# Twenty-one products of constants on TensorE around the change from a mixture of experts to an attention stage

## What was changed

Products of arrays that are on chip anyway are added on TensorE; no other instruction reads what they write. Four are issued after round 16 of the mixture (the second product of the last expert and the scatter of the last but one), six after round 17 (the last scatter): 128 x 128 by 128 x 512 in 16-bit floats, from the first-layer weights of the last expert into the bank `gat`. In the attention stage six are issued ahead of the wait for the normalised tokens of the first sequence, into the bank of its transposes, and five after the query projection of the first sequence, into a bank of the scores: 112 x 112 by 112 x 448.

```diff
+STEADY_SEAM = {E0: 4, E0 + 1: 6}
+STEADY_HEAD = {("cx", 0): 6, ("cq", 0): 5}
@@ experts0_stage, TensorE
+                def steady(count):
+
+                    for n in range(count):
+                        pe.matmul(gat[:, 0:4 * SLOTS], core.w_first[:, (E0 - 1) % RING, 0, 0:SLOTS],
+                                  core.w_first[:, (E0 - 1) % RING, 0, 0:4 * SLOTS], start=True, stop=True)
+
                 gather(0)
                 for i in range(E0 + 2):
...
                     if i >= 2:
                         scatter(i - 2)
+                    if i in STEADY_SEAM:
+                        steady(STEADY_SEAM[i])
@@ l1_attention_stage, TensorE
                         wait_read(*order[order.index((what, b, j)) - depth])
+                    steady = STEADY_HEAD.get((what, b), 0) if j == 0 else 0
+                    if what == "cx":
+                        for n in range(steady):
+                            pe.matmul(bank[0:S, 0:W], ident_scaled[:, 0:S], causal_heads[:], start=True, stop=True)
                     if what == "cx":
                         pe.wait_ge(normed, at("cx", b))
...
                         last.then_inc(q_written, 1)
+                        for n in range(steady):
+                            pe.matmul(banks["score"][0][0:S, 0:W], ident_scaled[:, 0:S], causal_heads[:], start=True, stop=True)
```

## The computation

```python
x = x + tanh(g_xattn[0]) * latent_attention(ctx, layernorm(x), mask)
x = x + tanh(g_ffn[0]) * mixture0(layernorm(x))          # 16 experts, sinkhorn routing, capacity 64
# inside mixture0, for each expert e:
#   expert_in  = layernorm(x)[idx[e]]
#   h          = gelu(expert_in @ w1[e] + b1[e])
#   expert_out = h @ w2[e] + b2[e]
#   out[idx[e]] += gates[e] * expert_out
x = x + tanh(g_xattn[1]) * cross_attention(layernorm(x), ctx, ctx)   # 16 heads of 16, 375 keys
#   q = query @ Wq + bq; attn = softmax(q k^T * SCALE); out = attn v; out @ Wo + bo
x = x + tanh(g_ffn[1]) * transformer_block(x)            # causal self-attention, then 8 experts, top 2
```

## The kernel as it stood

| what | value |
|---|---|
| time, median of 3 runs | 385.48 us (384.83 to 387.56) |
| the profiled execution's own time | 383.98 us |
| its span, slowest core | 382.1 us (all cores 380.4 to 382.1) |
| mean granted TensorE clock of that core | 0.897 of full speed |
| busy in the span: TensorE, VectorE, ScalarE, GpSimd | 330.0, 216.7, 187.8, 149.4 us |
| busy from 228 to 236 us: TensorE, VectorE | 7.29, 6.02 us (sums of four windows of 2 us) |
| VectorE row maximum over 375 keys (L1589) | x32, mean 546 ns |

### Its profile

How to read it: one execution, slowest core, us unless ns; L and a number is a source line. 1 busy time by engine, 2 the same in 40 slices (tenths; PEclk the granted TensorE clock), 3 DMA queues, 4 the chain that set the end, 5 groups by cost and what they waited for, 6 DMA issues and landing times. The chain is left out here.

```text
span 382.1 us, 7498 instructions; the slowest of 8 cores (380.4 to 382.1 us)
## 1 busy us (share of the span) xinstructions
PE 330.0 (86%) x2827; PEld 269.8 (71%) x2827; DVE 216.7 (57%) x486; ACT 187.8 (49%) x426; POOL 149.4 (39%) x84
## 2 busy tenths in 40 slices
PE   0988987599399999999999739999998967999996
PEld 0434755366398888889888525898766746999996
DVE  3477774624844655355542337676355634898863
ACT  2276663122365665656655164655325533657541
POOL 2000060300197676787873027653020003676600
PEclk9999999655589999999999956999869966999999
DMA  5697800790035999999999131623000004155000
GB/s 142 165 330 231 263 3 0 211 280 12 0 111 133 263 264 268 358 312 312 305 323 315 38 113 58 209 99 132 2 2 0 3 0 130 39 167 164 3 2 24
DMA packets 37035, 55.24 MB, mean 145 GB/s; under 512 B 2666, under 2 KB 27656, under 8 KB 36872
## 3 DMA queue, kind: packets, MB, share of 16 engines
q1 hardware_dynamic: 36472, 54.53, 47.4%
q10 hardware_dynamic: 528, 0.24, 0.2%
HBM read 53.38 MB, written 0.23 MB: 140 GB/s over the span
## 5 line engine op out<-in xcount | busy, mean ns | idle before, releaser
L776 POOL TENSOR_TENSOR w_first<-w_staged,w_first 128x1024 f16<-128x1024 f32 x32 | 71.1, 2242 | 55.1 <-ACT w_first L767 55.1
L1354 POOL TENSOR_TENSOR m_split<-w_staged,m_split 128x1024 f16<-128x1024 f32 x24 | 52.0, 2184 | 34.4 <-ACT m_split L1347 15.8
L1284 PE MATMUL ex_yb<-w_second,ex_h 128*128 128x256 f32 x256 | 59.2, 384 | 0.2 <-DVE ex_yf L1175 0.2
L1284 PEld LDWEIGHTS ex_yb<-w_second,ex_h 128*128 128x128 f32 x256 | 47.4, 190 | 6.2 <-issue 0.5
L1272 PE MATMUL ex_hid<-ex_xT,w_first 128*128 128x128 f16 x768 | 47.5, 224 | 0.9 <-ACT ex_xT L1216 0.8
L1272 PEld LDWEIGHTS ex_hid<-ex_xT,w_first 128*128 128x128 f16 x768 | 44.9, 100 | 3.6 <-issue 3.4
L1229 ACT ACTIVATE ex_h<-ex_hid,b 128x128 f32<-128x128 f32 x128 | 36.5, 369 | 14.2 <-PE ex_hid L1272 14.2
L1180 DVE SCALAR_TENSOR_TENSOR ex_y<-ex_yf,ex_slot_gate,ex_y 128x256 f16<-128x256 f32 x16 | 26.7, 1667 | 9.3 <-ACT ex_y L1243 9.3
L767 DVE CAST w_first<-w_staged 128x1024 f16<-128x1024 f32 x15 | 18.8, 1257 | 21.9 <-DMA w_staged<-in_w 21.9
L2010 DVE TENSOR_TENSOR ex_split<-ex_p,ex_split 128x224 f16<-128x224 f32 x32 | 28.4, 887 | 0.2 <-ACT ex_split L2058 0.2
L2083 PE MATMUL ex_u<-hT,m_split 128*128 128x224 f16 x192 | 24.7, 267 | 1.4 <-PEq L107 1.4
(11 more groups left out here) (332 smaller groups left out, 599.1 us busy)
## 6 DMA issues: line engine op xcount, KB each, us to landing
w_staged<-in_w SPq DMA_DIRECT2D x16, 1024.0 KB, 15.9
w_second<-in_w SPq DMA_DIRECT2D x16, 1024.0 KB, 14.0
w_staged<-in_m_w SPq DMA_DIRECT2D x24, 512.0 KB, 7.0
b<-in_b SPq DMA_DIRECT2D x1, 2048.0 KB, 11.6
xa_wl<-in_w0l SPq DMA_DIRECT2D x1, 768.0 KB, 12.6
k<-khi SPq DMA_DIRECT2D x16, 46.9 KB, 8.2
ctx<-in_ctx SPq DMA_DIRECT2D x2, 281.2 KB
rows<-in_rows SPq DMA_DIRECT2D x1, 544.5 KB, 17.2
```

The lines of the kernel that those rows point to most:

```text
L776: eng.tensor_tensor(core.w_first[:, e % RING, 1, at], core.w_staged[:, e % STAGES, at], core.w_first[:, e % RING, 0, at], ALU.subtract).th ...
L1284: last = pe.matmul(yb[0:SLOTS, 0:D], h[:, e % 2, f, :], core.w_second[:, e % RING, f * D:(f + 1) * D], start=(f == 0), stop=(f == FC - 1))
L1354: eng.tensor_tensor(core.m_split[e][:, 1, n, :], core.m_staged[:, e % M_STAGED, n, :], core.m_split[e][:, 0, n, :], ALU.subtract).then_inc ...
```

## Measured

The kernel needs nearly the same time, 0.4% more.

The changed kernel takes 387.4 us against 385.6 us, medians of 20 runs each; the ratio is 1.004, with an interval of 1.0023 to 1.0056. The forecast was 382.5 us: the sign is wrong, and the time lies outside the range of 380.0 to 386.0 us.

A forecast was written before the change was run, and what follows sets the result against it. TensorE was taken as the tighter engine in the half-clock opening, VectorE at full clock. Savings of 0.35, 1.0, 0.2 and 1.5 us sum to 3.05, less 0.1 of delay: 385.5 - 2.95 = 382.5 us, range 380.0 to 386.0.

The forecast's parts named there:

- The prices of the products and where they fit: Around the change of stages: four in 0.9 us, six in 1.3, six in 1.15, five in 0.95, all inside TensorE's waits.
- The longest gap left: Across the change from mixture to attention: about 1.7 us idle on TensorE, against a fall 3 us after work grew thin.
- The clock holds: From the mixture's end through the start of attention: TensorE stays at full clock instead of half for some 16.5 us.
- The gain in the opening: At the start of the attention stage, full clock was to save 3.05 us, or 2.95 us net.
- 0.1 us of delay: At the change of stages: possible lateness from the added products, subtracted from the 3.05 us gain.
- The transposes, the projection and q: Early attention stage at full clock: first transpose saves 0.35 us, query projection 1.0 us, transposes of q 0.2 us.
- The score stretch: From the transposes of q to about 237 us: VectorE sets the pace, 8.3 us shrink to about 6.8, saving 1.5.
- clock falls later in the attention stage may move either way: Later attention stage: falls may shift for better or worse; no term in the sum, only the range of 380.0 to 386.0.
- the half clock of the opening: Start of the attention stage: some 16.5 us at 1.2 GHz, whose removal was to give 3.05 us.
- The rival of the prediction: Stage change: clock still falls, six products end 0.6 us late, five 0.4 us late: 386.5 us; no separate chance given.

The follow-up runs named there:

- the delay of six sums: Six sums of 112 x 256 numbers on VectorE ahead of the first division of the attention results, added to the kernel before: ratio 1.0267, about 395.9 us.

## Afterwards

### Why the prediction was wrong

The forecast was 382.5 us, 3 us faster. Measured were 387.4 against 385.6 us, a ratio of 1.004 (1.0023 to 1.0056).

The main cause: the gain of 1.2 to 1.4 us that the added products bring at the start of the attention stage (the opening, from its first normalised tokens to the first division of its results) moves the work behind it to a worse place against the moments at which the chip changes TensorE's clock. On four of eight cores, the slowest among them, the unchanged work from the self-attention's normalised tokens to the end takes 121.5 to 121.6 instead of 117.4 to 118.2 us. The slowest core counts, and against the slowest before it loses 4.07 us there, gains 1.20 in the opening, and began the stage 0.32 us later: 385.3 instead of 382.1 us in the two traces. The cause is shown from both sides: eleven more useless products (2.1 us) in the untouched kernel, which leave its opening as it was, put seven of eight cores in the same slow place (121.5 to 121.6 us), and the kernel took 1.0136 of its time, 3 us more than the eleven alone cost. Seven useless products in the changed kernel, 1.32 us that take the lead back, left none of the six cores observed in that place, and a core that had held the clock needed 160.0 instead of 162.1 us from the first normalised tokens to the end. The ratio of that kernel to the one before was 1.0025 (0.9996 to 1.0053): not resolved from 1.004, but under the 1.008 that 1.3 us more in the same place would have given.

How much of the median this slow place explains is less clear. In 28 executions of the kernel before, the slowest core ended at 383.7 us in the median, in 18 of the changed kernel at 385.3 us; the mean over all cores rose only from 382.0 to 382.2 us. So it is the spread that grew, and the average core lost almost nothing. In 9 of the 18 the slowest core had the mean clock of the slowest core in the trace, 0.907. In the other 9 it had another mean clock (0.896 to 0.905), so something else may have made it late: in the trace core 7, with 0.897, gained nothing in the opening, needed 119.6 us from the self-attention's normalised tokens to the end, and ended at 384.7 us. Why such cores end late was not tested.

Point by point:

- The prices of the products and where they fit: near. Forecast as 0.9, 1.3, 1.15 and 0.95 us, four took 1.04, six 1.47, six 1.31 and five 1.30 us on the slowest core (the five began at half clock), and the waits were long enough. The longest gap left was 1.66 us, forecast as 1.7.
- "The clock holds": only half right. It held over the end of the mixture on every core, but on six of eight it then fell at 221 to 224 us. On four of these it was back 3.4 us later, on two only by 237 us. What let it fall there, the gap of 1.66 us or the thin work around it, was not separated.
- The gain in the opening, forecast as 3.05 us (2.95 us after 0.1 us of delay): mis-sized. The transposes, the projection and q were to give 1.55 us; on the two cores where the clock held there they gave 1.15 us (from the normalised tokens to the transposes of q 3.98 instead of 5.13 us), on the other six nothing. The score stretch was to give 1.5 us, as VectorE was to set its pace at full clock, and gave 1.1 to 1.4 us on the four cores that held the clock through it; from 228 to 236 us VectorE was busy for 6.5 us there and TensorE for 5.6, on the slowest core, where before it was 6.0 and 7.3. Together 1.2 to 2.1 us on six cores, nothing on two, and 1.20 us on the slowest.
- The step that failed and turned the sign: "clock falls later in the attention stage may move either way", which put that term at nothing in the sum. On the slowest core it was 4.07 us of loss. It was not even around nothing: in the trace before all eight cores were in a good place (117.4 to 118.2 us from the self-attention's normalised tokens to the end), where the cores of all traces span 116.1 to 121.7 us. A shift could win a little over 1 us and lose 4. And with eight cores, of which the slowest counts, one in a bad place is enough.
- The prediction priced the half clock of the opening, not that of the later stretches, and its length alone says little of its price. The time at half clock in a stretch is its length times (1 - mean granted clock) times 2. In the opening of the slowest core it fell from 26.28 x 0.26 x 2 = 13.7 us to 25.08 x 0.07 x 2 = 3.5 us, and these 10.2 us were worth 1.20 us, 0.1 us for each. In the stretch from the self-attention's normalised tokens to its first key transpose it rose from 12.58 x 0.14 x 2 = 3.5 us to 14.80 x 0.24 x 2 = 7.1 us, and these 3.6 us cost 2.22 us, 0.6 us for each: TensorE is busy there for 12.5 of 12.6 us, VectorE for 4.4. The mean clock rose, and so did the time.

The rival of the prediction, a fall in spite of the products with products at half clock ahead of real work (386.5 us), is close in time, but not by its mechanism. The clock did fall in spite of the products on six cores, but after the six products. Real work was hardly late: where the clock stayed at half, on two cores, the transposes of q came 5.26 instead of 5.13 us after the tokens. With the eleven products of the attention stage alone they were 0.2 to 0.4 us late, and that kernel took 385.4 us all the same.

On the clock the Trainium skill, TensorE: Matmul & The Clock Gate, section "What's actually happening", says that the activity counting is free-running and does not restart with the kernel. The traces agree: two cores of one execution of the kernel with the eleven products alone, with the same code and an opening of 25.5 us each, needed 116.1 and 121.6 us from the self-attention's normalised tokens to the end. The same section puts the penalty of the ramp to full clock below 1% of a typical kernel's span. The difference between these two cores, 5.5 us of 380 or 1.4%, is another cost: it comes from falls far behind the start.

Left open: why the cores of the kernel before all come to the stage at nearly the same place against the clock. The stretch ahead of the stage varies too: in the trace before its last statistics start at 216.8 to 219.3 us, though all cores run the same code, and in the trace after at 216.7 to 220.5 us.

### What to carry to other kernels

Products that only keep TensorE's clock up are worth what TensorE bounds in the stretch at half clock, not the length of the stretch: here 0.1 us for each microsecond where VectorE was almost as busy and took over the pace at full clock, against 0.6 where TensorE alone set it. Before such a change, list every later stretch at half clock and ask what it will meet when the work comes a microsecond or two earlier; a kernel whose cores all agree sits in one place of that pattern, and a small gain can take it out, in part of its cores. Look at the slowest core of many executions, not of one trace. To test such a cause, shift the work with products that keep TensorE busy; here a delay on VectorE, which feeds it, made a fall of its own.

### What the runs showed of the hardware

- A shift of 1.3 to 2.1 us moved the unchanged rest of a core by 3.5 us, between 118.0 and 121.5 us. Eleven products cost 2.1 us by themselves and about 5.2 us in the kernel.
- The clock falls under a busy TensorE too. On the slowest core after it fell at 274.8 us, inside 48 products of 17 columns that follow one another without a wait (TensorE is busy for 2.50 of the 2.50 us ahead of 274.5 us), and the second 24 took 4.10 instead of 2.44 us.
- A sum of 112 x 128 numbers on VectorE, 0.29 to 0.60 us in the traces of the other kernels, took 2.09 us when the delay of six sums brought it beside a pass of GpSimd over 128 x 1024 numbers (2.12 us from 250.69 us). The cause was not tested.
